# Routed experts in three passes of rounded heads and remainders, with the down products two experts behind

## Chip, core and metric

The kernel runs on one core of a Trainium2 chip. The metric is the time of one execution in microseconds (us) of device time, as the median of several runs.

## The reference, cut

Two transformer layers on x (2 x 1024 x 256). The change is in the feed-forward part of layer 0, a mixture of 64 experts, of which each token takes six:

```
scores = softmax(x @ w_router.T)
topw, topi = top_k(scores, 6)                  # weights made to sum to one
for each expert e:                             # 64 of them
    y_e = (silu(x @ wg[e]) * (x @ wv[e])) @ wo[e]
    out += combine[:, e, None] * y_e
out += shared expert (same form, swg, swv, swo)
```

wg and wv are 256 x 176, wo is 176 x 256 for each expert. All is float32.

## The kernel before

The stages run one after another: layer 0 attention, a stage that joins residuals, routes the tokens and computes the shared expert (the streamed stage, to about 848 us), the routed experts (`moe_experts`, L978, about 850 to 1173 us), the overflow tiles (`moe_overflow`), layer 1 attention, and the last feed-forward part (`layer1_ffn`, from about 2206 us).

Before the experts run, every token's row has been scattered by its slot into the table `slots` in memory: 256 rows for each expert, and rows beyond that in overflow tiles of 128. `moe_experts` goes through the 64 experts in 16 rounds of four (`QUAD`); the first and the last round are written out and the others are a loop, on every engine alike. For expert e:

- SyncE loads its 256 rows (`rows`, four buffers) and its weights: `wgv` (gate weights in columns 0 to 175, value weights in 192 to 367, so 2 x 368 columns a partition) and `wo` (2 x 256). Four experts are loaded ahead; the load of e + 4 is issued behind the store of e's result, which waits for `y_copied` (L1026).
- TensorE turns the rows (`turn`, four transposes into `x_ps`, L1069), VectorE copies them into `rowsT` (L1136), TensorE multiplies by `wgv` in three column blocks into `up_ps` (`expert_up`, L947), ScalarE makes silu of the gate part (L953, L954), VectorE multiplies by the value part (L959 to L961) into `hid`, TensorE multiplies by `wo` into `y_ps` (`expert_down`, L966, L967), ScalarE copies the result out (L1114) and SyncE stores it.
- TensorE's order in a round step is: up products of e, transposes of e + 1, down products of e - 1. `rowsT`, `up_ps`, `gate`, `hid` and `out` have two buffers, `x_ps` and `y_ps` one.
- GpSimd does nothing but fetch the first four overflow tiles once 32 experts are done (`load_over`, L970, a register load and five transfers a tile).

The products are float32 products: the compiler makes two TensorE instructions of each, so 12 records for the up products of an expert and 8 for the down products. Elsewhere in the kernel (layer 1 attention, `layer1_ffn`) products are made in three passes (`three_passes`, L145): each operand is split into a rounded head (ScalarE's copy into type float32r) and a remainder (a subtraction on VectorE or GpSimd), and head x head, head x remainder and remainder x head are added up.

Of the kernel before, what the change touches and what calls it, by code (L numbers as in the profile page):

```python
# [7 lines left out]
ALU = mybir.AluOpType  # L8
# [969 lines left out]
def moe_experts(nc, m, c, a, slots, wgv, wo, bufs, over_table, over_rows, over_first, over_loaded):  # L978

    NG4 = NE // QUAD  # L980
    with ExitStack() as ctx:
        l = Mem(nc, ctx)
        rows = l.sb("rows", [P, QUAD, 2, D])
        xT = l.sb("rowsT", [P, 2, DK, SLOTS])
        gate = l.sb("ex_gate", [P, 2, 2, SLOTS])
        hid = l.sb("ex_hid", [P, 2, 2, SLOTS])
        out = l.sb("ex_out", [P, 2, 2, D])
# [6 lines left out]
        d = sems(m, "ex", "padded rows_cleared x_turned x_copied up_done gate_done hid_done y_done y_copied")  # L994
# [5 lines left out]
        def rounds(eng, quad, first=0):  # L1000

            quad(0)
            with eng.Fori(1, NG4 - 1) as g:
                quad(g)
            quad(NG4 - 1)
# [6 lines left out]

        with nc.Block() as block:

            @block.sync
            def _(sp):
# [5 lines left out]

                def quad(g):
                    for b in range(QUAD):
                        e = g * QUAD + b
                        sp.wait_ge(d["y_copied"], e + 1)  # L1026
                        sp.dma_start(region[bass.ds(e, 1)].rearrange("o p t d -> p (o t) d"), out[:, b % 2]
                                     ).then_inc(stored[b % 2], 16)
                        if not is_last(g):
                            load(e + QUAD, b)  # L1030
                        else:
                            over(QUAD + b, b)

# [7 lines left out]
                quad(0)  # L1041
                with sp.Fori(1, NG4 - 1) as g:
                    quad(g)
                quad(NG4 - 1)
# [4 lines left out]
            def _(pool):  # L1049
                pool.wait_ge(d["rows_cleared"], 1)  # L1050
                pool.wait_ge(d["y_copied"], NE // 2)
                for b in range(QUAD):
                    u = QUAD + b
                    load_over(pool, a, slots, over_table, b, over_rows[:, u], wgv[:, u], wo[:, u], over_first)

            @block.tensor
            def _(pe):
                def turn(g, b):

                    e = g * QUAD + b  # L1060
                    if b < QUAD:
                        pe.wait_ge(r_loaded[b], g * 16 + 16)
                    else:
                        pe.wait_ge(r_loaded[0], g * 16 + 32)
                    if not (is_first(g) and b == 0):
                        pe.wait_ge(d["x_copied"], e)
# [1903 lines left out]
```

## Time and profile before

| | |
|---|---|
| median of three runs | 2366.43 us (2366.07 to 2373.8) |
| profiled execution, its own time | 2371.17 us |
| its span, first to last instruction | 2369.4 us |
| TensorE busy | 2051.6 us, 87% |
| VectorE, ScalarE, GpSimd busy | 56%, 48%, 29% |
| granted clock of TensorE, mean | 0.924 |

One execution was recorded on the chip; all times of rows are from its span's start. PE is TensorE, PEld its weight loads, DVE VectorE, ACT ScalarE, POOL GpSimd, SP SyncE (SPq: its queue of transfers). L947 is line 947 of the kernel; a line can be that of a helper. Matmuls are pipelined and their ends are modelled, so two records overlap, and what a matmul costs is read from the distance of starts. Spans on POOL are rough. Merged rows (x4) run from the first start to the last end. In brackets stands the idle time ahead of an instruction and what ended it.

### The profile page before, as it was taken

The numbers are of one execution on the slowest core, as the hardware profiler recorded it, in microseconds if no ns is written. First come the engines' busy times: TensorE is split into PE (matmuls) and PEld (weight loads), VectorE is DVE, ScalarE is ACT, GpSimd is POOL, SyncE is SP. The second block draws the span as 40 slices with busy tenths as digits, with TensorE's granted clock in tenths as the row PEclk, the third lists the DMA queues.
The fourth block names the chain that finished last, engine by engine and source line by source line (L and its number), as shares of the span: only waits on it lengthen the run. The fifth ranks groups of instructions, "written<-read, shape, count | busy, mean of one in ns | idle before, by whom it ended". The sixth has DMA issues, their size and how long they took to land. (4 is left out here: it accounts for less than half of the span.)

```text
span 2369.4 us, 39184 instructions
## 1 busy us (share of the span) xinstructions
PE 2051.6 (87%) x11006; PEld 1343.5 (57%) x11070; DVE 1323.3 (56%) x2945; ACT 1139.5 (48%) x2358; POOL 676.6 (29%) x771
## 2 busy tenths in 40 slices
PE   4887999999767679999847899999788999997698
PEld 1442233332245558888733467777654777775587
DVE  4776888887155644433326666666346555543433
ACT  0673577767633122222213467777334777772322
POOL 1221000000054500020034167777300566661100
PEclk7895899999977879999978999999899999998899
DMA  7943000000341147787632012111100011012000
GB/s 213 289 82 54 1 1 0 0 0 2 82 141 67 74 134 226 225 258 224 185 104 63 14 28 54 41 52 42 38 0 1 20 25 32 23 35 69 0 19 18
DMA packets 186848, 173.79 MB, mean 73 GB/s; under 512 B 20756, under 2 KB 171654, under 8 KB 185735
## 3 DMA queue, kind: packets, MB, share of 16 engines
q1 hardware_dynamic: 174662, 143.23, 22.0%
q0 software_dynamic: 10720, 29.44, 3.7%
q8 instruction: 45, 0.74, 0.1%
q14 instruction: 45, 0.36, 0.1%
q10 hardware_dynamic: 1376, 0.02, 0.0%
HBM read 96.15 MB, written 61.60 MB: 67 GB/s over the span
## 5 line engine op out<-in xcount | busy, mean ns | idle before, releaser
L2517 POOL TENSOR_TENSOR w_rest<-work,w_head 128x512 fp32r<-128x512 f32 (+3 forms) x384 | 395.2, 1041 | 225.0 <-ACT w_head L2474 220.8
L769 DVE TENSOR_REDUCE half_max<-m_ps 128x1 f32<-128x512 f32 x512 | 316.8, 684 | 53.4 <-PE m_ps L694 52.8
L2363 DVE TENSOR_REDUCE piece_max<-m_ps 128x1 f32<-128x512 f32 (+3 forms) x384 | 201.1, 549 | 204.7 <-PE m_ps L2290 161.5
L823 ACT ACTIVATE weights<-s_ps 128x512 f32<-128x512 f32 x512 | 266.4, 604 | 100.0 <-PE s_ps L709 100.0
L2470 ACT ACTIVATE work<-s_ps 128x512 f32<-128x512 f32 (+3 forms) x384 | 187.4, 488 | 101.7 <-PE s_ps L2318 77.3
L2474 ACT ACTIVATE w_head<-work 128x512 fp32r<-128x512 f32 (+3 forms) x384 | 201.3, 524 | 57.6 <-PE o_ps L2327 46.1
L694 PE MATMUL m_ps<-kT,qT 96*128 (+1 forms) x512 | 211.8, 416 | 6.7 <-DVE half_max L769 4.5
L709 PE MATMUL s_ps<-qT,kT 99*128 (+1 forms) x512 | 191.1, 385 | 7.3 <-ACT weights L823 7.3
L2327 PE MATMUL o_ps<-w_head,lat_head 128*128 128x512 f32 (+3 forms) x384 | 184.3, 480 | 1.6 <-POOL w_rest L2517 1.3
L947 PE MATMUL ex_up_ps<-rowsT,ex_wgv 128*128 128x256 f32 (+1 forms) x768 | 179.2, 384 | 4.6 <-DMA ex_wo<-in_L_ffn_wo_dram 3.7
L947 PEld LDWEIGHTS ex_up_ps<-rowsT,ex_wgv 128*128 128x128 f32 (+1 forms) x768 | 143.9, 188 | 28.7 <-issue 2.7
L1136 DVE COPY rowsT<-ex_x_ps 128x512 f32<-128x512 f32 x64 | 44.3, 692 | 182.2 <-PE ex_x_ps L1069 182.2
L709 PEld LDWEIGHTS s_ps<-qT,kT 99*128 (+1 forms) x512 | 49.0, 98 | 160.7 <-ACT weights L823 66.8
L2310 PE MATMUL s_ps<-q_head,k_head 128*128 128x512 f32 (+3 forms) x384 | 137.6, 358 | 1.5 <-DVE k_rest L2447 1.5
L721 PE MATMUL o_ps<-weights,v_now 128*32 128x512 f32 x1024 | 136.2, 604 | 0.0
L2327 PE MATMUL o_ps<-w_rest,lat_head 128*128 128x512 f32 (+3 forms) x384 | 133.7, 348 | 0.0
L2310 PE MATMUL s_ps<-q_rest,k_head 128*128 128x512 f32 (+3 forms) x384 | 133.6, 348 | 0.0
L2310 PE MATMUL s_ps<-q_head,k_rest 128*128 128x512 f32 (+3 forms) x384 | 133.2, 347 | 0.0
L2327 PE MATMUL o_ps<-w_head,lat_rest 128*128 128x512 f32 (+3 forms) x384 | 132.9, 346 | 0.0
L1442 POOL DMA_INDIRECT slots<-xn,slot x96 | 94.8, 988 | 104.2 <-DVE slot L1751 77.7
L859 POOL COPY v_now<-v 128x83 f32 (+1 forms) x64 | 16.0, 256 | 375.3 <-PE o_ps L721 370.0
L1913 PE MATMUL q_ps<-w_q,qaT 96*128 96x512 f32 x256 | 118.8, 615 | 4.5 <-DVE q_oth L2001 4.0
(380 smaller groups left out, 4193.4 us busy)
## 6 DMA issues: line engine op xcount, KB each, us to landing
slots<-zero SPq DMA_DIRECT2D x8, 3456.0 KB, 27.5
rows<-slots SPq DMA_DIRECT2D x64, 256.0 KB, 2.9
slots<-ex_out SPq DMA_DIRECT2D x64, 256.0 KB, 2.1
ex_wgv<-in_L_ffn_wg_dram SPq DMA_DIRECT2D x72, 176.0 KB, 2.8
ex_wgv<-in_L_ffn_wv_dram SPq DMA_DIRECT2D x72, 176.0 KB, 3.3
ex_wo<-in_L_ffn_wo_dram SPq DMA_DIRECT2D x72, 128.0 KB, 3.2
oT<-work SPq DMA_DIRECT2D x64, 128.0 KB
w_down<-l_inverse SPq DMA_DIRECT2D x32, 256.0 KB
```

The source lines that it names most:

```text
L694: pe.matmul(m_ps[:, BANK[u], :], q_g[0:QK0, g, j, qt * P:(qt + 1) * P], k_g[0:QK0, g, j, kh * 512:(kh + 1) * 512], start=True, stop=True). ...
L709: pe.matmul(s_ps[:, BANK[u], :], k_g[0:ROWS0, g, j, kt * P:(kt + 1) * P], q_g[0:ROWS0, g, j, qh * 512:(qh + 1) * 512], start=True, stop=Tr ...
L721: i = pe.matmul(o_ps[32 * j:32 * j + 32, :], v_now[:, kt, VW * j:VW * j + 32], w[:, s % 2 * 4 + j, :], start=kt == 0, stop=kt == TB - 1, s ...
L769: dve.tensor_reduce(half_max[:, u:u + 1], m_ps[:, BANK[u], :], AX.X, ALU.max).then_inc(max_done, 1)
L823: act.activation(w[:, s % 2 * 4 + j, :], s_ps[:, BANK[4 * s + j], :], ACT.Exp, scale=HD ** -0.5).then_inc(w_done, 1)
L947: i = pe.matmul(out[j][0:w], wgv[:, k, j * P:j * P + w], xT[:, k, :], start=k == 0, stop=k == DK - 1)
L2310: pe.matmul(s_ps[:, u, c0:512], ks[:, keys], qs[:, qh, c0:512], start=i == 0, stop=False)
L2327: x = pe.matmul(o_ps[:, qh, c0:512], ls[:, kt, :], ws[:, s % 3, c0:512], start=kt == 0 and i == 0, stop=s in LAST and i == 2)
L2363: dve.tensor_reduce(piece_max[:, qt, k0 // 512:k0 // 512 + 1], m_ps[:, r % 2, 0:n], AX.X, ALU.max).then_inc(d["max_done"], 1)
L2470: act.activation(w[:, s % 3, c0:512], s_ps[:, s % 3, c0:512], ACT.Exp, scale=SM1).then_inc(d["w_done"], 1)
L2474: act.activation(w_head[:, s % 3, c0:512], w[:, s % 3, c0:512], ACT.Copy).then_inc(d["w_head_done"], 1)
L2517: pool.tensor_tensor(w_rest[:, s % 3, c0:512], w[:, s % 3, c0:512], w_head[:, s % 3, c0:512], ALU.subtract).then_inc(d["w_rest_done"], 1)
```

## The change

The expert stage's up and down products become three-pass products. For each expert ScalarE writes the heads of `wgv`, `wo` and the hidden values, VectorE the head and the remainder of the turned rows and the remainder of the hidden values, GpSimd the remainders of `wgv` and `wo`. Heads and remainders of rows and up weights have two buffers, those of the down weights and hidden values four. The transposes and ScalarE's heads of the up weights run two experts ahead, the down products two behind (one ahead and one behind before). The load of e + 4 waits for the row transposes and both weight remainders of e instead of the store of e, and the store of e - 2 follows it in SyncE's queue. GpSimd fetches its four overflow tiles after rounds 8 to 11, one after each. The streamed stage, the overflow stage and all else stay.

```diff
-xT = l.sb("rowsT", [P, 2, DK, SLOTS])
+x_head, x_rest = l.sb("rowsT_head", [P, 2, DK, SLOTS], F32R), l.sb("rowsT_rest", [P, 2, DK, SLOTS], F32R)
+gv_head, gv_rest = l.sb("gv_head", [P, 2, DK, WC], F32R), l.sb("gv_rest", [P, 2, DK, WC], F32R)
+o_head, o_rest = l.sb("o_head", [P, QUAD, 2, D], F32R), l.sb("o_rest", [P, QUAD, 2, D], F32R)
+h_head, h_rest = l.sb("ex_hid_head", [P, QUAD, 2, SLOTS], F32R), l.sb("ex_hid_rest", [P, QUAD, 2, SLOTS], F32R)
...
+
+def exists(g, b):
+
+    return not (is_last(g) and b >= QUAD) and not (is_first(g) and b < 0)
...
+        def store(g, b):
+            e = g * QUAD + b
+            sp.wait_ge(d["y_copied"], e + 1)
+            sp.dma_start(region[bass.ds(e, 1)].rearrange("o p t d -> p (o t) d"), out[:, b % 2]
+                         ).then_inc(stored[b % 2], 16)
+
         def quad(g):
             for b in range(QUAD):
                 e = g * QUAD + b
-                sp.wait_ge(d["y_copied"], e + 1)
-                sp.dma_start(region[bass.ds(e, 1)].rearrange("o p t d -> p (o t) d"), out[:, b % 2]
-                             ).then_inc(stored[b % 2], 16)
+                sp.wait_ge(d["x_turned"], e + 1)
+                sp.wait_ge(d["gv_rested"], e + 1)
+                sp.wait_ge(d["o_rested"], e + 1)
                 if not is_last(g):
                     load(e + QUAD, b)
                 else:
                     over(QUAD + b, b)
+                if exists(g, b - 2):
+                    store(g, b - 2)
...
+        rounds(sp, quad)
+        store(NG4, -2)
+        store(NG4, -1)
+        for b in range(2):
+            sp.wait_ge(stored[b], 16 * NE // 2)
+
+    @block.gpsimd
+    def _(pool):
+        def rest_up(g, b):
+            e = g * QUAD + b
+            pool.wait_ge(d["gv_headed"], e + 1)
+            pool.tensor_tensor(gv_rest[:, b % 2].rearrange("p k n -> p (k n)"),
+                               wgv[:, b % QUAD].rearrange("p k n -> p (k n)"),
+                               gv_head[:, b % 2].rearrange("p k n -> p (k n)"), ALU.subtract
+                               ).then_inc(d["gv_rested"], 1)
+
+        def rest_down(g, b):
+            e = g * QUAD + b
+            pool.wait_ge(d["o_headed"], e + 1)
+            pool.tensor_tensor(o_rest[:, b % QUAD].rearrange("p k n -> p (k n)"),
+                               wo[:, b % QUAD].rearrange("p k n -> p (k n)"),
+                               o_head[:, b % QUAD].rearrange("p k n -> p (k n)"), ALU.subtract
+                               ).then_inc(d["o_rested"], 1)
+
+        def quad(g):
+            for b in range(QUAD):
+                if exists(g, b + 2):
+                    rest_up(g, b + 2)
+                if exists(g, b + 1):
+                    rest_down(g, b + 1)
+
+        rest_up(0, 0)
+        rest_up(0, 1)
+        rest_down(0, 0)
         quad(0)
-        with sp.Fori(1, NG4 - 1) as g:
+        with pool.Fori(1, NG4 // 2) as g:
+            quad(g)
+        for i in range(QUAD):
+            quad(NG4 // 2 + i)
+            load_over(pool, a, slots, over_table, i, over_rows[:, QUAD + i], wgv[:, QUAD + i], wo[:, QUAD + i], over_first)
+        with pool.Fori(NG4 // 2 + QUAD, NG4 - 1) as g:
             quad(g)
         quad(NG4 - 1)
-        for b in range(2):
-            sp.wait_ge(stored[b], 16 * NE // 2)
-
-    @block.gpsimd
-    def _(pool):
-        pool.wait_ge(d["rows_cleared"], 1)
-        pool.wait_ge(d["y_copied"], NE // 2)
-        for b in range(QUAD):
-            u = QUAD + b
-            load_over(pool, a, slots, over_table, b, over_rows[:, u], wgv[:, u], wo[:, u], over_first)
...
         def turn(g, b):
             e = g * QUAD + b
-            if b < QUAD:
-                pe.wait_ge(r_loaded[b], g * 16 + 16)
-            else:
-                pe.wait_ge(r_loaded[0], g * 16 + 32)
+            pe.wait_ge(r_loaded[b % QUAD], g * 16 + 16 * (b // QUAD + 1))
             if not (is_first(g) and b == 0):
-                pe.wait_ge(d["x_copied"], e)
...
         def project(g, b):
             e = g * QUAD + b
-            pe.wait_ge(w_loaded[b], g * LOADS + LOADS)
-            pe.wait_ge(d["x_copied"], e + 1)
+            pe.wait_ge(d["gv_rested"], e + 1)
+            pe.wait_ge(d["x_rested"], e + 1)
             if not (is_first(g) and b < 2):
                 pe.wait_ge(d["hid_done"], e - 1)
-            expert_up(pe, wgv[:, b], xT[:, b % 2], up(b % 2)).then_inc(d["up_done"], 1)
+            u = b % 2
+            for j in range(3):
+                cols = slice(j * P, min(WC, j * P + P))
+                i = three_passes(pe, up(u)[j][0:cols.stop - cols.start],
+                                 [(gv_head[:, u, k, cols], gv_rest[:, u, k, cols], x_head[:, u, k, :], x_rest[:, u, k, :])
+                                  for k in range(DK)])
+            i.then_inc(d["up_done"], 1)
         def down(g, b):
             e = g * QUAD + b
-            pe.wait_ge(d["hid_done"], e + 1)
+            u = b % QUAD
+            pe.wait_ge(d["h_rested"], e + 1)
+            pe.wait_ge(d["o_rested"], e + 1)
             if not (is_first(g) and b == 0):
                 pe.wait_ge(d["y_copied"], e)
             for t in range(2):
-                i = expert_down(pe, hid[:, b % 2], wo[:, b % QUAD], y_ps[:, t, :], t)
+                tokens = slice(t * P, t * P + P)
+                i = three_passes(pe, y_ps[:, t, :], [(h_head[:, u, k, tokens], h_rest[:, u, k, tokens], o_head[:, u, k, :],
+                                                     o_rest[:, u, k, :]) for k in range(2)])
             i.then_inc(d["y_done"], 1)
         def quad(g):
             for b in range(QUAD):
                 project(g, b)
-                if not (is_last(g) and b == QUAD - 1):
-                    turn(g, b + 1)
-                if not (is_first(g) and b == 0):
-                    down(g, b - 1)
+                if exists(g, b + 2):
+                    turn(g, b + 2)
+                if exists(g, b - 2):
+                    down(g, b - 2)
         pe.wait_ge(d["padded"], 1)
         turn(0, 0)
+        turn(0, 1)
         rounds(pe, quad)
+        down(NG4, -2)
...
     def _(act):
+        def head_up(g, b):
+            e = g * QUAD + b
+            act.wait_ge(w_loaded[b % QUAD], g * LOADS + LOADS * (b // QUAD + 1))
+            if not (is_first(g) and b < 2):
+                act.wait_ge(d["up_done"], e - 1)
+            act.activation(gv_head[:, b % 2].rearrange("p k n -> p (k n)"),
+                           wgv[:, b % QUAD].rearrange("p k n -> p (k n)"), ACT.Copy).then_inc(d["gv_headed"], 1)
+
+        def head_down(g, b):
+            e = g * QUAD + b
+            act.wait_ge(w_loaded[b % QUAD], g * LOADS + LOADS * (b // QUAD + 1))
+            if not (is_first(g) and b < QUAD):
+                act.wait_ge(d["y_done"], e - QUAD + 1)
+            act.activation(o_head[:, b % QUAD], wo[:, b % QUAD], ACT.Copy).then_inc(d["o_headed"], 1)
+
+        def head_hidden(g, b):
+            e = g * QUAD + b
+            act.wait_ge(d["hid_done"], e + 1)
+            if not is_first(g):
+                act.wait_ge(d["y_done"], e - QUAD + 1)
+            act.activation(h_head[:, b], hid[:, b % 2], ACT.Copy).then_inc(d["h_headed"], 1)
+
         def copy_out(g, b):
             e = g * QUAD + b
             act.wait_ge(d["y_done"], e + 1)
-            if not (is_first(g) and b < 2):
-                if b >= 0:
+            if b < 0:
+                act.wait_ge(stored[b % 2], g * 32 - 16)
+            elif not is_first(g):
+                act.wait_ge(stored[b % 2], g * 32)
             act.activation(out[:, b % 2], y_ps[:, :, :], ACT.Copy).then_inc(d["y_copied"], 1)
         def quad(g):
...
                 expert_gate(act, up(b % 2), gate[:, b % 2], d["gate_done"])
-                if not (is_first(g) and b == 0):
-                    copy_out(g, b - 1)
-
+                if exists(g, b + 2):
+                    head_up(g, b + 2)
+                if exists(g, b + 1):
+                    head_down(g, b + 1)
+                head_hidden(g, b)
+                if exists(g, b - 2):
+                    copy_out(g, b - 2)
+
+        act.wait_ge(d["padded"], 1)
+        head_up(0, 0)
+        head_up(0, 1)
+        head_down(0, 0)
         rounds(act, quad)
+        copy_out(NG4, -2)
...
@@ -1133,17 +1218,25 @@
             dve.wait_ge(d["x_turned"], e + 1)
             if not (is_first(g) and b < 2):
                 dve.wait_ge(d["up_done"], e - 1)
-            dve.tensor_copy(xT[:, b % 2], x_ps[:, :, :]).then_inc(d["x_copied"], 1)
+            dve.tensor_copy(x_head[:, b % 2], x_ps[:, :, :]).then_inc(d["x_headed"], 1)
+            dve.wait_ge(d["x_headed"], e + 1)
+            dve.tensor_tensor(x_rest[:, b % 2], x_ps[:, :, :], x_head[:, b % 2], ALU.subtract
+                              ).then_inc(d["x_rested"], 1)
         def quad(g):
             for b in range(QUAD):
                 e = g * QUAD + b
-                if not (is_last(g) and b == QUAD - 1):
-                    copy_in(g, b + 1)
                 dve.wait_ge(d["gate_done"], e * 2 + 2)
                 if not (is_first(g) and b < 2):
-                    dve.wait_ge(d["y_done"], e - 1)
+                    dve.wait_ge(d["h_headed"], e - 1)
+                    dve.wait_ge(d["h_rested"], e - 1)
                 expert_hidden(dve, up(b % 2), gate[:, b % 2], hid[:, b % 2]).then_inc(d["hid_done"], 1)
+                if exists(g, b + 2):
+                    copy_in(g, b + 2)
+                dve.wait_ge(d["h_headed"], e + 1)
+                if not is_first(g):
+                    dve.wait_ge(d["y_done"], e - QUAD + 1)
+                dve.tensor_tensor(h_rest[:, b], hid[:, b % 2], h_head[:, b], ALU.subtract).then_inc(d["h_rested"], 1)
...
+        copy_in(0, 1)
```

`three_passes` is not changed:

```
def three_passes(pe, out, terms):
    n = 0
    for a_head, a_rest, b_head, b_rest in terms:
        for a, b in ((a_head, b_head), (a_head, b_rest), (a_rest, b_head)):
            i = pe.matmul(out, a, b, start=n == 0, stop=n == 3 * len(terms) - 1)
            n += 1
    return i
```

## Rows read from the trace of the kernel before

**Rows 1.** Stretches: busy us of PE, PEld, DVE, ACT, POOL; clock, DMA share, GB/s

```profile
900.00:950.00 50.00, 50.00 (x253) 43.54 (x252) 21.26 (x44) 13.04 (x32) 0.00 (x0) 1.00 0.77 227
...
1030.00:1035.00 5.00, 4.34 (x22) 3.70 (x23) 1.13 (x3) 1.22 (x3) 1.61 (x3) 1.00 1.06 374
```

**Rows 2.** TensorE in order of time (start us, us), one expert of the middle

```profile
1003.75 0.60 PE L1069 MATMUL ex_x_ps<-ident,rows 128*128 128x128 f32 x4
...
1004.19 0.60 PE L966 MATMUL ex_y_ps<-ex_wo,ex_hid 128*128 128x256 f32 x2
...
1005.92 2.75 PE L947 MATMUL ex_up_ps<-rowsT,ex_wgv 128*128 128x256 f32 x12
...
1008.51 0.60 PE L1069 MATMUL ex_x_ps<-ident,rows 128*128 128x128 f32 x4
```

**Rows 3.** Same stretch, ScalarE and VectorE of the expert projected until 1008.51

```profile
1008.99 0.36 ACT L954 ACTIVATE ex_gate<-ex_up_ps 48x256 f32<-48x256 f32 x1
...
1009.87 0.42 DVE L959 TENSOR_TENSOR ex_hid<-ex_gate,ex_up_ps 64x256 f32<-64x256 f32 x1
...
1010.74 0.42 DVE L961 TENSOR_TENSOR ex_hid<-ex_gate,ex_up_ps 48x256 f32<-48x256 f32 x1
```

**Rows 4.** TensorE in order of time, second and last three-pass product of the end

```profile
2354.03 0.28 PE L154 MATMUL y_ps<-down_rest,hid_head 128*128 128x256 f32 x1
...
2365.30 0.28 PE L154 MATMUL y_ps<-down_head,hid_rest 128*128 128x256 f32 x1
```

**Rows 5.** Groups by shape, after 2150 us (busy us, mean ns | idle before, releaser)

```profile
L2839 DVE TENSOR_TENSOR hid_rest<-hid,hid_head 128x512 fp32r<-128x512 f32 x32 | 21.9, 686 | 0.4
L2800 ACT ACTIVATE hid_head<-hid 128x512 fp32r<-128x512 f32 x32 | 20.0, 625 | 4.1 <-DVE hid L2853 4.1
```

**Rows 6.** Groups by shape on GpSimd, whole run, same columns

```profile
L2517 POOL TENSOR_TENSOR w_rest<-work,w_head 128x512 fp32r<-128x512 f32 x192 | 253.3, 1321 | 202.4 <-ACT w_head L2474 202.1
...
L2517 POOL TENSOR_TENSOR w_rest<-work,w_head 128x256 fp32r<-128x256 f32 x64 | 48.2, 753 | 2.1
```

**Rows 7.** GpSimd and VectorE in order of time, two meetings in the second attention

```profile
1657.58 3.99 POOL L2517 TENSOR_TENSOR w_rest<-work,w_head 128x512 fp32r<-128x512 f32 x3
...
1659.38 1.04 DVE L2409 SCALAR_TENSOR_TENSOR x<-w_down,weight,x 128x256 f32<-128x256 f32 x1 [0.27 <-DMA w_down<-slots,slot]
...
1675.76 5.05 POOL L2517 TENSOR_TENSOR w_rest<-work,w_head 128x512 fp32r<-128x512 f32 x4
...
1677.68 3.42 DVE L2409 SCALAR_TENSOR_TENSOR x<-w_down,weight,x 128x256 f32<-128x256 f32 x1 [1.98 <-DMA w_down<-slots,slot]
```

**Rows 8.** GpSimd and VectorE in order of time, first projection stage

```profile
152.08 0.75 DVE L412 TENSOR_TENSOR rot_oth<-qkv_ps,rot 128x256 f32<-128x256 f32 x2
...
152.21 1.15 POOL L472 TENSOR_TENSOR rest<-val,stack 128x512 f32<-128x512 f32 x1 [2.90 <-ACT stack L520]
```

**Rows 9.** Order of time, TensorE at the first expert

```profile
856.33 5.49 PE L947 MATMUL ex_up_ps<-rowsT,ex_wgv 128*128 128x256 f32 x12 [1.62 <-DMA ex_wo<-in_L_ffn_wo_dram]
...
861.61 0.68 PE L1069 MATMUL ex_x_ps<-ident,rows 128*128 128x128 f32 x4
```

**Rows 10.** Order of time, end of the expert stage

```profile
1163.29 0.59 PE L966 MATMUL ex_y_ps<-ex_wo,ex_hid 128*128 128x256 f32 x2
...
1173.56 0.48 DVE L1262 MEMSET ov_hid<- 128x512 f32 x1 [8.10 <-PEq L1013]
```

**Rows 11.** GpSimd's transfers for the first two overflow tiles, order of time

```profile
1017.78 0.60 POOL L974 DMA_DIRECT2D orows<-slots  x1 [184.90 <-issue]
...
1021.20 0.55 POOL L974 DMA_DIRECT2D orows<-slots  x1 [0.16 <-issue]
```

**Rows 12.** SyncE's queue, first and last transfer of one round; stores of the page

```profile
1006.88 0.40 SPq L1027 DMA_DIRECT2D slots<-ex_out  x1
...
1009.71 0.34 SPq L935 DMA_DIRECT2D ex_wo<-in_L_ffn_wo_dram  x1
...
slots<-ex_out SPq DMA_DIRECT2D x64, 256.0 KB, 2.1
```

More of the change, by code:

```diff
@@ L993, in moe_experts @@
         stored = [m.sem(f"ex_stored{b}") for b in range(2)]
-        d = sems(m, "ex", "padded rows_cleared x_turned x_copied up_done gate_done hid_done y_done y_copied")
+        d = sems(m, "ex", "padded rows_cleared x_turned x_headed x_rested gv_headed gv_rested o_headed o_rested up_done "
+                 "gate_done hid_done h_headed h_rested y_done y_copied")
         region = slots[0:OVER0, :].rearrange("(e t p) d -> e p t d", p=P, t=2)
@@ L998, in up, with rounds @@
             return [up_ps[:, u, j, 0:SLOTS] for j in range(3)]
-        def rounds(eng, quad, first=0):
+        def rounds(eng, quad):
             quad(0)
@@ L1040, in _ @@
                     load(b, b)
-                quad(0)
-                with sp.Fori(1, NG4 - 1) as g:
-                    quad(g)
-                quad(NG4 - 1)
+                rounds(sp, quad)
+                store(NG4, -2)
+                store(NG4, -1)
                 for b in range(2):
@@ L1049, in _ @@
             def _(pool):
-                pool.wait_ge(d["rows_cleared"], 1)
-                pool.wait_ge(d["y_copied"], NE // 2)
-                for b in range(QUAD):
-                    u = QUAD + b
-                    load_over(pool, a, slots, over_table, b, over_rows[:, u], wgv[:, u], wo[:, u], over_first)
+                def rest_up(g, b):
[21 more added lines that the diff above has]
+                rest_down(0, 0)
+                quad(0)
+                with pool.Fori(1, NG4 // 2) as g:
[4 more added lines that the diff above has]
+                with pool.Fori(NG4 // 2 + QUAD, NG4 - 1) as g:
+                    quad(g)
+                quad(NG4 - 1)
             @block.tensor
@@ L1060, in turn @@
                     e = g * QUAD + b
-                    if b < QUAD:
-                        pe.wait_ge(r_loaded[b], g * 16 + 16)
-                    else:
-                        pe.wait_ge(r_loaded[0], g * 16 + 32)
+                    pe.wait_ge(r_loaded[b % QUAD], g * 16 + 16 * (b // QUAD + 1))
                     if not (is_first(g) and b == 0):
-                        pe.wait_ge(d["x_copied"], e)
+                        pe.wait_ge(d["x_rested"], e)
                     for k in range(DK):
@@ L1108, in copy_out @@
                     act.wait_ge(d["y_done"], e + 1)
-                    if not (is_first(g) and b < 2):
-                        if b >= 0:
-                            act.wait_ge(stored[b % 2], g * 32 + b // 2 * 16)
-                        else:
-                            act.wait_ge(stored[1], g * 32 - 16)
+                    if b < 0:
+                        act.wait_ge(stored[b % 2], g * 32 - 16)
+                    elif not is_first(g):
+                        act.wait_ge(stored[b % 2], g * 32)
                     act.activation(out[:, b % 2], y_ps[:, :, :], ACT.Copy).then_inc(d["y_copied"], 1)
```

## The prediction

> **What bounds the kernel now.** I first read the stretches of the expert stage [rows 1]: in 900 to 950 us TensorE is busy 50.0 of 50 us at a granted clock of 1.00 (the 2.4 GHz level), while VectorE has 21, ScalarE 13, GpSimd nothing, and the transfers take 0.77 of their engines. So TensorE alone sets this stage. Then TensorE in order of time [rows 2]: one expert is four transposes (1003.75 to 1004.19, 0.44 us), eight records of the down products (to 1005.92, 1.73 us) and twelve of the up products (to 1008.51, 2.59 us): 4.76 us without a gap, 0.216 us for each record of 256 columns. From the end of the first up products at 861.61 [rows 9] to that of the last at 1163.29 [rows 10] there are 63 experts, 4.789 us each: 63 x 4.755 and 2.1 us of waits, which lie where GpSimd fetches the overflow tiles [rows 1, 11].
>
> **TensorE after the change.** The final feed-forward stage already runs three-pass products of 256 columns with a new weight load each. From the row at 2354.03 to that at 2365.30 there are 94 steps [rows 4]: 0.120 us each. Up products: 3 column blocks x 2 x 3 passes = 18, 2.16 us. Down products: 2 x 2 x 3 = 12, 1.44 us. The transposes stay at 0.44. Sum 4.04 us for 4.76: at most 0.72 us an expert, 46 us in all, and only if all else fits into 4.04.
>
> **The other engines per expert.** ScalarE: both gates end 0.84 us after the up products (1008.99 + 0.36 - 1008.51) [rows 2, 3]. New are three copies. 128x512 takes 0.625 us [rows 5]; the up weights have 2 x 368 = 736 columns, between 0.63 (no dearer) and 0.90 (in proportion); I take 0.86, by the step from 48x256 at 0.36 [rows 3] to 128x512. With the old copy out (0.6, counted as 0.625): 0.84 + 0.86 + 3 x 0.63 = 3.6 us. VectorE: three products of the hidden values (1009.87 to 1010.74 + 0.42: 1.29 us [rows 3]), and copy and remainder of the rows and the hidden remainder at 0.686 each [rows 5]: 3.35 us. GpSimd: 512 columns 1.32 us, 256 columns 0.753 [rows 6], so 2.2 ns a column and 1.82 for 736 (1.90 in proportion); the pair 3.14 us, at most 3.22. SyncE issues the same six transfers in some 3.2 us (1006.88 to 1009.71 + 0.34) [rows 12]. All lie under 4.04, none by much.
>
> **The port of VectorE and GpSimd.** Here I see the danger. A product of VectorE with both inputs in SBUF started at 1677.68, took 3.42 us and ended at 1681.10, 0.29 us after GpSimd's group of four subtractions (1675.76 + 5.05 = 1680.81) [rows 7]: it stood through two whole further passes. Another, at 1659.38, ended at 1660.42, in the midst of a group of three that ran to 1661.57 [rows 7]: that one got in between two passes. A VectorE product with one input in PSUM runs beside GpSimd undisturbed: two of 256 columns took 0.75 us together across the start of a GpSimd pass [rows 8]. Of the new operations only the hidden remainder has both inputs in SBUF (the remainder of the rows reads PSUM), so it alone meets GpSimd; when let in it ends some 0.55 us after GpSimd's (0.29, and 0.26 more for 512 instead of 256 columns, 0.686 - 0.42 [rows 3, 5]).
>
> **One round laid out.** Time 0 is the end of expert e's up products, hand-overs 0.1 us each (an estimate). ScalarE's gates end at 0.84, the head of the up weights at 1.70, of the down weights at 2.3. GpSimd subtracts from 1.8 to 3.6 and, with no pause, to 4.85; then it idles until 4.06 + 1.8 = 5.86. VectorE makes hidden values, then copy and remainder of the rows, then asks for the hidden remainder at about 4.0, is shut out until 4.85 and ends at 5.40, which is 1.34 in the next round; from there 1.29 + 1.4 brings it to 4.0 again. The transposes that follow the next up products write the buffer which that row remainder empties, and stand at 4.04: just in time. ScalarE is done at 3.7. So the round closes on TensorE with next to no reserve at VectorE: I take 4.06 us. Were GpSimd's pair 1 us longer, the loop (transposes, down, up: 4.04 us over two rounds; VectorE's turn shifted by its last end) would grow by a third of that, until GpSimd's own sum with the let-in, 3.14 + 0.55 = 3.7, passes the round. Between 4.04 and 4.4 I call open. The load for e + 4 now waits for GpSimd's down remainder of e, at 0.8, and is read first at 8.9; the store is queued behind it and is ready at 3.7: neither bites. The waits on the down products two experts behind have two rounds of room.
>
> **Where rounds break.** (1) Start: weights are there at 856.33 [rows 9]; before the first product now come a copy (0.86), a subtraction (1.82) and two hand-overs: 859.2. The first products run at the lower clock level (1.2 GHz) as today (5.28 us for 12 records, 0.44 instead of 0.216 [rows 9]), so 18 x 0.24 = 4.3 us: end at 863.5, 1.9 later. (2) Filling: in the first rounds GpSimd has a backlog and works without pause, the first hidden remainder waits for its end (about 8.0 us after the first up products), and the hidden values of the next expert wait behind it: TensorE loses 2 to 7 us, I take 6. The first two rounds have no down products: -2 x 1.44. (3) The overflow loads on GpSimd: one tile took 1017.78 to 1021.20 [rows 11], 3.4 us, now four times between rounds. GpSimd is then 2.5 us behind, works without pause, and VectorE's hidden remainder is shut out for one to two pairs more; behind it stand hidden values and rows, for which TensorE and ScalarE wait until GpSimd runs dry. 0.5 us each if VectorE is let in between, up to 5 if not; I take 3.3, 13 in all. Today's 2.1 us of waits go. (4) End: today 10.3 us from the last up products to the first operation behind the stage (1163.29 to 1173.56) [rows 10], in which SyncE's last tile follows the last store. Afterwards the tile goes first, but two down products with their copies (2 x 1.44 and 2 x 0.63) and a head stand behind the last up products: last copy at about 8.2, issue 0.4 and landing 2.1 [rows 12], 0.5 to the next stage: 11.2.
>
> **Sum.** 863.5 + 63 x 4.06 (255.8) - 2.9 + 6 + 13 + 11.2 = 1146.6 for 1173.6: 27 us less. The profiled execution took 2371.17 us (span 2369.4), so 2344; the median of the three runs is 2366.43, 4.7 below that execution, so I predict 2366.4 - 27 = 2339.
>
> **Rivals.** (A) The forecast, 4.06 us a round with starved VectorE at the start and at four loads: own range 2328 to 2350. (B) VectorE is let in at every boundary, as at 1659.38: the filling costs 3 and the loads 0.5 each, 14 us less: 2325. For it speaks that row, against it the one at 1677.68. The Trainium skill, "SBUF — State Buffer", section "Who interferes with whom", has the loser blocked for the whole instruction of the other; by that rule one pass is the most that VectorE waits, which is this case; the wait through two further passes in [rows 7] disagrees. (C) GpSimd becomes the bound: its pair and the let-in would have to rise from 3.7 to 4.4. At that round 63 x 0.34 = 21 us more: 2360. Against it the narrow bounds of [rows 6]. (D) Transfers bind: their share of 0.77 at 4.76 us is 3.67 us of work an expert, 0.90 of a round of 4.06; if no more than 0.86 can be kept up, the round is 4.27 and the time 2352. Against it: 374 GB/s and a full share in 1030 to 1035 [rows 1]. (E) The slower side: also VectorE's operations with one input in SBUF take turns with GpSimd (three hidden products 1.29, row remainder and hidden remainder 0.55 each). The round is then 3.14 + 2.39 = 5.5 us, 63 x 1.47 = 93 us more: 2432. It decides against the change as soon as more than 1.6 us of VectorE's work per expert (4.76 - 3.14) takes turns; [rows 8] speak against it.
>
> **How the numbers follow.** Chances: A 0.58, B 0.18, C 0.12, D 0.08, E 0.04. A measurement of this kernel can tell about 0.5% from no change, 11.8 us, so "faster" ends at 2354.6: A nearly whole (0.55), B, half of D and a little of C give 0.80; within 0.5%, most of C, the rest of A and D: 0.14; slower: E and the tail of C, 0.06. The range runs from B's lower end, 2320, to C, 2360.
>
> **What would show it.** Right: three-pass up products 0.12 us apart, 4.06 us from one expert's gates to the next, GpSimd idle about 1 us a round, hidden remainders recorded at 1.4 us instead of 0.69 (their wait included) and row remainders at 0.69; holes of some us in TensorE at four places behind GpSimd's loads and in the first rounds. Wrong: a period above 4.2 with TensorE waiting for the row remainder (C, or E if the hidden products are longer than 0.42), for weights (D), or no holes at the loads (B). A granted clock below 1.00 inside the stage would spoil every term.

## The result, and the profile after

The changed kernel takes 2325.38 us (median of 8 runs, 2320.12 to 2333.82), the kernel before, timed beside it, 2370.16 (8 runs, 2366.07 to 2377.2): a ratio of 0.9815, 95% interval 0.9796 to 0.9834, 44.8 us less by the medians. The profiled execution took 2323.39 us, its span 2321.9, TensorE's mean granted clock 0.920.

| | before | after |
|---|---|---|
| TensorE busy | 2051.6 us, 87% | 2013.0 us, 87% |
| VectorE, ScalarE, GpSimd busy | 56%, 48%, 29% | 62%, 54%, 38% |
| expert stage begins (first memset) | 848.94 | 839.86 |
| expert stage, to the memset of the overflow stage | 324.6 us | 282.3 us |
| overflow stage, to the memset of `q_tok` | 50.3 us | 54.7 us |

The change is inside the expert stage, and 42.3 us of the 47.5 us between the two spans lie there. The earlier begin and the longer overflow stage don't belong to it: a second profile of the kernel before (b0, below) begins the stage at 838.02 and takes 54.6 us for the overflow stage, with an expert stage of 324.2. So stages are compared from here on; their begin wanders between 835 and 850 us over the executions profiled here.

Stretches of the changed kernel's expert stage (columns as in [rows 1], which they answer):

```profile
900.00:950.00 50.00, 50.00 (x425) 49.36 (x424) 48.44 (x76) 37.13 (x75) 37.99 (x26) 1.00 0.88 266
...
1010.00:1040.00 30.00, 29.34 (x249) 28.80 (x248) 28.47 (x42) 20.45 (x42) 28.63 (x25) 1.00 0.97 295
```

TensorE is still busy without a gap at a granted clock of 1.00 (the 2.4 GHz level), but VectorE went from 21.3 to 48.4 of 50 us: two engines are full now. Where loads run beside it (1010 to 1040) the transfers reach 295 GB/s, above the 266 of a plain round.

One round in order of time, first VectorE, then GpSimd (start us, us; [rows 3, 7] are of the same view):

```profile
979.75 0.42 DVE L959 TENSOR_TENSOR ex_hid<-ex_gate,ex_up_ps 64x256 f32<-64x256 f32 x1
...
980.62 0.42 DVE L961 TENSOR_TENSOR ex_hid<-ex_gate,ex_up_ps 48x256 f32<-48x256 f32 x1
981.07 0.69 DVE L1221 CAST rowsT_head<-ex_x_ps 128x512 fp32r<-128x512 f32 x1
981.80 0.69 DVE L1223 TENSOR_TENSOR rowsT_rest<-ex_x_ps,rowsT_head 128x512 fp32r<-128x512 f32 x1
982.40 1.37 DVE L1239 TENSOR_TENSOR ex_hid_rest<-ex_hid,ex_hid_head 128x512 fp32r<-128x512 f32 x1
983.81 0.42 DVE L959 TENSOR_TENSOR ex_hid<-ex_gate,ex_up_ps 64x256 f32<-64x256 f32 x1
...
986.46 1.38 DVE L1239 TENSOR_TENSOR ex_hid_rest<-ex_hid,ex_hid_head 128x512 fp32r<-128x512 f32 x1
```

```profile
980.21 1.78 POOL L1068 TENSOR_TENSOR gv_rest<-ex_wgv,gv_head 128x736 fp32r<-128x736 f32 x1 [1.04 <-ACT gv_head L1165]
981.95 1.28 POOL L1076 TENSOR_TENSOR o_rest<-ex_wo,o_head 128x512 fp32r<-128x512 f32 x1
984.25 1.78 POOL L1068 TENSOR_TENSOR gv_rest<-ex_wgv,gv_head 128x736 fp32r<-128x736 f32 x1 [1.02 <-ACT gv_head L1165]
```

A record starts when the engine asks, so it holds the wait for GpSimd. The hidden remainder asks at 982.40 in the midst of GpSimd's 512-column pass and is recorded at 1.37 us in place of 0.69: half of it is a wait. It ends 0.54 us after that pass (983.23), and VectorE goes on at once with the next expert's hidden values. GpSimd pauses about 1 us a round for the head of the up weights. From the remainder at 922.03 to the one at 998.51 there are 19 rounds, 4.025 us each.

Behind a GpSimd load (GpSimd, then VectorE):

```profile
1001.89 0.58 POOL L935 DMA_DIRECT2D ex_wo<-in_L_ffn_wo_dram  x1
1002.47 1.79 POOL L1068 TENSOR_TENSOR gv_rest<-ex_wgv,gv_head 128x736 fp32r<-128x736 f32 x1
1004.20 1.76 POOL L1076 TENSOR_TENSOR o_rest<-ex_wo,o_head 128x512 fp32r<-128x512 f32 x1
```

```profile
1002.56 2.26 DVE L1239 TENSOR_TENSOR ex_hid_rest<-ex_hid,ex_hid_head 128x512 fp32r<-128x512 f32 x1
```

Here VectorE asks as a 736-column pass begins, and at 1004.82 it is done, 0.56 us after that pass. The 512-column pass behind it takes 1.76 us instead of 1.28: it made room. What that costs TensorE stands in the waits of 870 to 1100 us (engine, line, waited for: us, times, longest), and for the filling in those of 855 to 870:

```profile
PE ex_x_ps L1111 <- DVE rowsT_rest L1223: 2.8, 4, 0.8
```

```profile
PE ex_x_ps L1111 <- DVE rowsT_rest L1223: 2.6, 2, 1.6
```

Four waits for four loads, 2.8 us in all, and 2.6 us for the filling. The end of the stage, to be set beside [rows 10]:

```profile
1118.28 0.60 ACT L1189 ACTIVATE ex_out<-ex_y_ps 128x512 f32<-128x512 f32 x1 [2.17 <-DMA slots<-ex_out]
...
1122.15 0.48 DVE L1356 MEMSET ov_hid<- 128x512 f32 x1 [8.26 <-PEq L1021]
```

### The profile page after: what moved, and what is told of

Same layout as the page of the kernel before. It is cut to its first block and busy times, and to the rows that moved or that the text cites. A ratio compares the mean times of both kernels' runs of the same rounds, so it can differ in the third digit from the quotient of the medians.

```text
span 2321.9 us, 41319 instructions
## 1 busy us (share of the span) xinstructions
PE 2013.0 (87%) x11646; PEld 1342.7 (58%) x11710; DVE 1448.0 (62%) x3073; ACT 1251.3 (54%) x2550; POOL 879.0 (38%) x899
## 5 line engine op out<-in xcount | busy, mean ns | idle before, releaser
L1068 POOL TENSOR_TENSOR gv_rest<-ex_wgv,gv_head 128x736 fp32r<-128x736 f32 x64 | 114.4, 1788 | 68.4 <-ACT gv_head L1165 68.3
L2381 PE MATMUL m_ps<-k_head,qT 128*128 128x256 bf16 (+3 forms) x358 | 112.9, 346 | 7.6 <-DVE piece_max L2457 5.3
L154 PE MATMUL ex_up_ps<-rowsT_head,gv_head 128*128 128x256 f32 (+1 forms) x384 | 108.2, 282 | 1.0 <-POOL gv_rest L1068 1.0
```

What stands on the lines that cost most here:

```text
L154: i = pe.matmul(out, a, b, start=n == 0, stop=n == 3 * len(terms) - 1)
```

## Experiments

All are edits of the changed kernel, apart from b0; the code is shown cut and shortened. The time measured is that of the expert stage (282.3 us in the changed kernel) in one profiled execution. In two executions of the kernel before, this stage differs by 0.4 us.

**b0: the kernel before, a second profile.**

> The kernel before, once more, for a second profile of it. In its first profile the expert stage began at 848.94 us and the overflow stage took 50.3 us (its memset to the memset of q_tok); the changed kernel and its four variants so far begin at 838.7 to 843.9 us and take 54.0 to 56.2 us there, though the change touches neither. Theory 1 (the two profiles of before and after fell differently): this profile begins at 839 to 844. Theory 2 (it belongs to the program): 848 to 850 again, and 50 to 51 us for the overflow stage.

The stage begins at 838.02, a little ahead of theory 1's 839 to 844, the overflow stage takes 54.6 us (1162.23 to 1216.80), the expert stage 324.2. Theory 1: both differences outside the stage are spread between executions.

**e1: the hidden remainder on GpSimd.**

```
 pool quad:   rest_up(g, b + 2); rest_down(g, b + 1)
+             rest_hidden(g, b)     # hid - h_head
 dve quad:
-             dve.tensor_tensor(h_rest[:, b], hid[:, b % 2], h_head[:, b], ALU.subtract)
```

> The changed kernel with the hidden remainder moved from VectorE to GpSimd, so that no VectorE instruction of a round has two inputs in SBUF. In the changed kernel's trace GpSimd spends 1.74 us on the 736-column pass and 1.26 on the 512-column one where nothing shares with it, and idles about 1 us a round while it waits for gv_head. Theory 1 (GpSimd becomes the bound, its waits close up): 1.74 + 1.26 + 1.26 = 4.26, a round of 4.3 to 4.5 in place of 4.03, the expert stage (first memset to the overflow stage's memset, 282.4 us) 17 to 30 us longer. Theory 2 (its wait for gv_head is part of a chain and stays): 5.2 a round, some 70 us longer. Theory 3 (VectorE's turn is what bounds the changed kernel): the round falls under 4.03 and the stage is shorter.

303.3 us, 21 longer: theory 1. GpSimd is busy 100.00 of 100 us between 900 and 1000, without a wait; its groups there (busy us, mean ns | idle before):

```profile
L1068 POOL TENSOR_TENSOR gv_rest<-ex_wgv,gv_head 128x736 fp32r<-128x736 f32 x24 | 42.4, 1766 | 0.0
L1086 POOL TENSOR_TENSOR ex_hid_rest<-ex_hid,ex_hid_head 128x512 fp32r<-128x512 f32 x24 | 30.8, 1282 | 0.0
```

This is the bound that rival C named, at 4.24 us a round (35 rounds from the remainder at 860.09 to the one at 1008.32). The longer rounds are 63 x 0.21 = 13 us of the 21; most of the rest are the four loads, which GpSimd now can't make up for: the hidden remainders at 1008.32 and 1015.69, on both sides of the first, are 7.37 us apart.

**e2: GpSimd without a pause.**

```
 pool rest_down:
+    pool.tensor_tensor(again, wo[:, b % QUAD], o_head[:, b % QUAD], ALU.subtract)
     pool.tensor_tensor(o_rest[:, b % QUAD], wo[:, b % QUAD], o_head[:, b % QUAD], ALU.subtract)
```

> The changed kernel with one more 512-column pass on GpSimd a round (the down weights' remainder once more, into a buffer that nobody reads), so that GpSimd works without a pause: 1.74 + 1.26 + 1.26 = 4.26 us of its own a round. Hand-over theory (VectorE's instruction with two inputs in SBUF is let in at the end of whatever GpSimd pass is running): each hidden remainder is recorded at no more than 1.8 + 0.69 = 2.5 us, GpSimd stretches by 0.69 once a round, 4.26 + 0.69 = 4.95, a round of 4.95 to 5.1 and a stage 58 to 70 us longer. Shut-out theory (the prediction's price for the filling and the loads: VectorE is let in only when GpSimd stops): hidden remainders recorded at 4.3 us and more, two passes at least inside most of them, a round of 5.5 or more and a stage over 90 us longer.

344.6 us, 62 longer, as the hand-over theory has it; but that the total fits is luck, as there are two kinds of round. Plain rounds take 4.68 us, less than that theory's 4.95, and in them each hidden remainder takes 2.0 us: it is let in at the first boundary between two passes. Behind each of the four loads one is shut out, for 11.41, 7.29, 9.43 and 7.68 us. Behind the first load, GpSimd and then VectorE in order of time:

```profile
1025.60 1.75 POOL L1069 TENSOR_TENSOR gv_rest<-ex_wgv,gv_head 128x736 fp32r<-128x736 f32 x1
1027.29 1.30 POOL L1079 TENSOR_TENSOR again<-ex_wo,o_head 128x512 fp32r<-128x512 f32 x1
...
1035.71 1.25 POOL L1079 TENSOR_TENSOR again<-ex_wo,o_head 128x512 fp32r<-128x512 f32 x1
1036.93 1.70 POOL L1082 TENSOR_TENSOR o_rest<-ex_wo,o_head 128x512 fp32r<-128x512 f32 x1
1041.29 1.76 POOL L1069 TENSOR_TENSOR gv_rest<-ex_wgv,gv_head 128x736 fp32r<-128x736 f32 x1 [2.66 <-ACT gv_head L1171]
```

```profile
1026.10 11.41 DVE L1245 TENSOR_TENSOR ex_hid_rest<-ex_hid,ex_hid_head 128x512 fp32r<-128x512 f32 x1
```

It asks at 1026.10, lets eight passes end (the last at 1036.96) and gets in with the ninth, behind which GpSimd would have run dry. Behind the fourth load VectorE gets in only when GpSimd has stopped. So both theories have their case, and each of e6 and e7 takes one suspect away.

**e3: two passes of the up products.**

```
-    i = three_passes(pe, up(u)[j], [(gv_head, gv_rest, x_head, x_rest) for k in range(DK)])
+    for k in range(DK):
+        pe.matmul(up(u)[j], gv_head[:, u, k, cols], x_head[:, u, k, :], ...)
+        i = pe.matmul(up(u)[j], gv_rest[:, u, k, cols], x_head[:, u, k, :], ...)
```

> The changed kernel without one of the three passes of the up products: the weights' heads by the rows' remainders are left out of the result, all splits stay. TensorE's own round falls by 6 x 0.120 = 0.72, from 4.03 to 3.31. Theory 1 (the next bound is GpSimd with VectorE's turn, 1.74 + 1.26 + 0.69 = 3.69, ScalarE at 3.6 beside it): a round of 3.7 to 3.9, the stage 8 to 21 us shorter than 282.4. Theory 2 (TensorE alone binds, everything else has room): 3.3, the stage 45 us shorter. Theory 3 (the transfers, 260 to 280 GB/s in the expert slices, already set the pace): no change, within 4 us.

284.0 us, 1.7 longer: the time of theory 3, by another road. Its plain rounds are within the 3.7 to 3.9 us of theory 1 (the remainders at 918.78 and 930.15 are three rounds apart, 3.79 each), with TensorE no longer full and VectorE full, and 282 GB/s moved:

```profile
900.00:1000.00 100.00, 92.31 (x740) 86.70 (x741) 96.80 (x157) 78.75 (x160) 80.44 (x57) 1.00 0.94 282
```

But behind the loads hidden remainders of 3.54, 5.13, 5.10 and 5.10 us stand, and the gain is lost there:

```profile
1017.55 5.13 DVE L1240 TENSOR_TENSOR ex_hid_rest<-ex_hid,ex_hid_head 128x512 fp32r<-128x512 f32 x1
```

**e4: the four loads in a row.**

```
 for i in range(QUAD):
-    quad(NG4 // 2 + i)
     load_over(pool, ..., i, ...)
+for i in range(QUAD):
+    quad(NG4 // 2 + i)
```

> The changed kernel with the four overflow loads that GpSimd issues (3.2 us each) one right after another ahead of one quad, not one behind each of four quads. In the changed kernel they cost TensorE 0.7 us each, 2.8 in all. Theory 1 (a load takes GpSimd's time, and about 2.5 us of it are covered by what GpSimd has done ahead): 4 x 3.2 - 2.5 = 10.3 us lost once, in one gap, the stage 7 to 8 us longer. Theory 2 (the prediction's: every load costs its whole 3.3 and the shut-out behind it, wherever it stands): no difference between the two places. Theory 3 (the loads cost by their traffic, not by GpSimd): the rows or weights of the experts come late behind them, TensorE waits for a DMA and not for gv_rested, and the stage is longer by under 3 us.

289.5 us, 7.2 longer: theory 1. No hidden remainder is asked for while GpSimd catches up (994.67 to 1000.59), so this run says nothing on the shut-out. One wait of TensorE, for GpSimd, took the place of four:

```profile
PE ex_up_ps L154 <- POOL gv_rest L1068: 8.9, 1, 8.9
```

**e5: loads on SyncE, stores ahead of the last loads.**

```
-    pool: load_over(pool, a, slots, over_table, i, ...)      # behind quads 8 to 11
+    sp:   load_over(sp, a, slots, over_table, i, ...)        # the same places
 sp last quad:
-    over(QUAD + b, b); store(g, b - 2)
+    store(g, b - 2); over(QUAD + b, b)
```

> The changed kernel with the four overflow loads of the middle issued on SyncE's queue instead of GpSimd's, at the same four places, and in the last quad with the store of a finished expert ahead of the overflow load. In the changed kernel's trace TensorE waits 2.8 us for the four GpSimd loads, and ScalarE's copy of the last expert waits 2.17 us in the tail for a store that stands behind the last overflow load. Theory 1 (both are paid where the trace shows them): the stage falls from 282.4 to 277 to 278 us. Theory 2 (SyncE's queue delays the experts' own loads behind each overflow load, some 0.9 MB): TensorE waits for weights instead, the stage is between 0 and 5 us longer.

280.7 us, 1.6 shorter: of theory 1 a third. TensorE's waits for row remainders from 880 to 1095 us are 0.3 us, and ScalarE's last copy starts at 1114.74 in place of 1118.28, the stage having begun at the same time. But from the end of that copy to the end of the stage 5.2 us pass instead of 3.3. The last store stands behind the last overflow load in both kernels, but here it is issued 0.9 us behind it (1114.46, 1115.37) instead of 3.8 (1115.08, 1118.90), and it takes 4.8 us to land; no store of the end took over 3.1 in the changed kernel. The median of five runs is 2315.8 us, ratio 0.9798 (0.9775 to 0.9822).

**e6: e2 with the loads on SyncE.**

> The kernel with one more GpSimd pass a round, its four overflow loads moved to SyncE's queue. With the loads on GpSimd that kernel ran a round of 4.68 us with hidden remainders of 2.0, each let in at the first boundary between two passes, but behind each load one remainder of 7.3 to 11.4 us, past five to eight passes; its stage took 344.6. Theory 1 (VectorE is shut out only when GpSimd comes back late from something with its next inputs ready): no remainder over 2.1 us in the loops, 63 x 4.68 + 28 = 323 us. Theory 2 (the shut-out comes by itself while GpSimd has no pause): remainders of 7 us and more are still there, the stage near 345.

320.1 us. Theory 1: sixty hidden remainders, all from the third expert on up to the last two, lie between 1.97 and 2.01 us; those between 900 and 1100 us:

```profile
L1252 DVE TENSOR_TENSOR ex_hid_rest<-ex_hid,ex_hid_head 128x512 fp32r<-128x512 f32 x43 | 85.6, 1991 | 0.0
```

By itself, GpSimd working without pause shuts nobody out.

**e7: e6 with GpSimd 3 us late at four places.**

```
 pool: quad(NG4 // 2 + i)
+      for j in range(3):
+          pool.tensor_tensor(late[:, 3 * i + j], still, still, ALU.subtract)
```

> The same kernel (one more GpSimd pass a round, loads on SyncE), with three GpSimd passes of 400 columns (some 1.0 us each, into a buffer nobody reads) at each of the four places where the loads stood. Theory 1 (what matters is that GpSimd is late by 3 us, whatever it did): a remainder of 5 us or more behind each of the four bursts, as behind the loads. Theory 2 (it is the issue of transfers by GpSimd): remainders stay at 2.5 us or under, and each burst costs its own 3.1 us, 12 us over the kernel without bursts.

328.9 us, 8.8 longer than e6 for four bursts of 2.92 us; the longest hidden remainder is 2.33. Theory 2, though a burst costs 2.2 us and not the 3.1 expected: being late is not the cause either. In all these runs VectorE was shut out only where GpSimd had just issued transfers.

**e8: e3 with the loads on SyncE.**

> The kernel with two passes of the up products (the weights' heads by the rows' remainders left out), and in addition the four overflow loads of the middle on SyncE's queue. With the loads on GpSimd its steady round was 3.78 us, VectorE busy 96.8% of it, but hidden remainders of 3.5 to 5.1 us behind the loads, and the stage took 284.0. Theory 1 (the shut-out behind GpSimd's loads is what took the shorter round back): 63 x 3.78 + 28 = 266 us, no remainder over 1.7 us in the loops. Theory 2 (the loads cost 0.7 us each there too, the rest was lost elsewhere): 281. In both the steady round stays at 3.7 to 3.8, not 3.31: VectorE's loop with its wait for GpSimd's 512-column pass is the next bound behind TensorE.

266.2 us: theory 1, to a fifth of a microsecond. No remainder is over 1.67 us, the round stays at 3.8, TensorE is busy 92.32 of 100 us and VectorE 96.75: with its wait for GpSimd VectorE is the next bound behind TensorE.

**e9: the down products one expert behind.**

```
 pe, act, sp quads:
-    down(g, b - 2) / copy_out(g, b - 2) / store(g, b - 2)
+    down(g, b - 1) / copy_out(g, b - 1) / store(g, b - 1)
```

> The changed kernel with the down products one expert behind the up products, as before, not two (the copy of the result and the store follow). In the changed kernel's trace a hidden remainder ends some 4.87 us behind the up products it belongs to (gates, hidden products, row splits, and its wait for GpSimd's 512-column pass). TensorE has 0.44 + 1.44 + 2.16 + 0.44 = 4.48 us of other work between. Theory 1: it waits 0.4 us a round, 4.4 in place of 4.03, the stage 20 to 28 us longer. Theory 2 (the phase of VectorE and GpSimd shifts until the remainder is let in earlier, 4.2 us behind): no change, within 5 us.

306.3 us, 24 longer: theory 1. From 880 to 1070 us TensorE waits for hidden remainders:

```profile
PE ex_y_ps L154 <- DVE ex_hid_rest L1234: 14.8, 23, 0.7
```

So the distance of two experts is worth 24 of the 42 us.

**e10: the down weights' remainder on VectorE.**

```
 pool quad:
-    rest_down(g, b + 1)
 dve quad, ahead of the hidden remainder:
+    dve.tensor_tensor(o_rest[:, b + 1], wo[:, b + 1], o_head[:, b + 1], ALU.subtract)
```

> The changed kernel with the remainder of the down weights (512 columns) on VectorE, not GpSimd. In the changed kernel VectorE is busy 97% of a steady round of 4.03 us, of which some 0.69 is the hidden remainder's wait; GpSimd is left with 1.74 us. Theory 1 (VectorE becomes the bound): 1.27 + 1.38 + 0.69 + 0.69 = 4.03 without any wait, and with a wait of 0 to 1.1 us for GpSimd's 736-column pass 4.1 to 5.1 a round; 4.5, the stage 30 us longer (4 to 67). Theory 2 (the wait it loses pays for the work it gains, phases settle): within 4 us of 282.4.

276.6 us, 5.7 *shorter*: neither theory's time. Its groups from 900 to 1000 us:

```profile
L1218 DVE TENSOR_TENSOR o_rest<-ex_wo,o_head 128x512 fp32r<-128x512 f32 x26 | 17.7, 681 | 0.0
L1236 DVE TENSOR_TENSOR ex_hid_rest<-ex_hid,ex_hid_head 128x512 fp32r<-128x512 f32 x25 | 17.1, 684 | 0.0
```

VectorE does one operation more and is as busy as before (96.83 of 100 us): the 0.69 us that it waited for GpSimd is what the new one costs. GpSimd has 1.78 us a round left, and the two no longer meet in a plain round. The last hidden remainder starts 268.3 us after the stage's begin instead of 273.3; between the tenth and the 34th expert, where no load runs, a round takes 3.97 us in place of 4.03, and over the four loads TensorE waits 0.8 us, not 2.8. One execution of it took 2324.6 us, its stage beginning 6.9 us later than in the changed kernel's profile.

**e11: only the loads on SyncE.**

> The changed kernel with the four overflow loads of the middle on SyncE's queue, and nothing else; the last quad's order as in the changed kernel. With the stores ahead of the overflow loads as well, the last up products were some 3 us earlier, but the stage was only 1.7 us shorter, since the last store then stood behind an overflow load. Theory 1 (the order of the last quad cost 1.5 to 2 us there): a stage of 279 to 279.5. Theory 2 (the end of the stage is set by the transfers in either order): 280.5 to 281.

279.0 us, 3.3 shorter: theory 1, the order of the last quad had cost e5 1.6 us. The last copy starts 275.0 us after the stage's begin, 274.8 in e5 and 278.4 in the changed kernel: the loads alone brought it forward. The median of six runs is 2323.1 us, ratio 0.9812 (0.9782 to 0.9842). Both e5 and e11 beat the changed kernel by the stage; by the whole time their intervals overlap that of the change, since 2 to 3 us in 2325 are less than the runs are apart.

## Why the prediction came out as it did

The prediction was 27 us less, 2339; measured were 44.8 us less, 2325.4, inside the range and outside the forecast's own 2328 to 2350. It is rival B's time.

**TensorE's round** held. Up products start 0.12 us apart; 4.025 us a round for the predicted 4.06, which is 2 us in 63 rounds. TensorE's own round is shorter than the 4.04 worked out, 3.97 at most (e10, where VectorE doesn't wait for GpSimd). The 0.05 on top lie at the four transposes, which wait for VectorE's row remainder: from 900 to 995 us they start 0.123 us apart on the mean, 0.109 in e10. VectorE's ring only just closes, as the prediction had it for its 0.02.

**The other engines** came near. GpSimd's passes take 1.78 and 1.28 us (1.82 and 1.32 expected), its pause 1.0 us (about 1), the hidden remainder is recorded at 1.37 (1.4), row remainders at 692 ns (0.69). It asks 0.45 us into the 512-column pass (0.4 laid out) and ends 0.54 us after it (0.55).

**Start and end.** From the begin of the stage to the end of the first up products 13.8 us passed; the prediction had 14.6. The end took 11.8 us (last up products 1110.34, memset 1122.15) for 11.2; not priced was the 2.17 us wait of the last copy for a store. That copy ends 8.5 us behind the up products all the same, for 8.2, so other parts of its chain were shorter than priced.

**The step that failed** is the price of starved VectorE: 6 us for the filling and 13 for the loads. Measured are 2.6 and 2.8. (e11, which takes the loads off GpSimd, is 3.3 us shorter.) The prediction took from [rows 7] the row at 1677.68, which waited through two further passes, and held that GpSimd working without pause does this. e6 refutes it as a rule: a GpSimd without any pause lets VectorE in at the first boundary sixty times, and e7 refutes it for a GpSimd that is late. In the filling GpSimd issued no load, and nobody was shut out: the longest remainder of the first four experts, at 869.34, took 1.67 us. At the loads the shut-out was there to be had: the same loads cost e3 and e2 remainders of 3.5 to 11.4 us, and e8 shows their price in a kernel with a shorter TensorE round, 284.0 - 266.2 = 17.8 us or some 4.4 each, above the 3.3 that the prediction took. The changed kernel was spared it: its longest remainder is 2.26 us. So rival B's number came out, but its reason, that VectorE is let in at every boundary, does not hold behind GpSimd's loads in e2 and e3; that the loads were cheap here was in part luck.

Why it was spared, the runs show only in part. In the changed kernel, where VectorE was let in behind a load (1002.56, 1019.58, 1036.52, 1053.46), the head for the pass after the next came 0.03 to 0.23 us after the boundary, since ScalarE's heads follow TensorE's pace. In e3, whose shorter rounds let ScalarE run ahead, it had been there 0.4 to 1.2 us at the boundaries that VectorE missed. That would fit a GpSimd which, once it has issued a transfer, keeps the turn as long as the input of the pass after the next is there. Three boundaries do not fit. In e3 VectorE got in at 1001.31 although that input was there. Behind e2's fourth load it was passed over at 1101.37 and at 1105.57, although the head came 0.08 and 5.5 us later (GpSimd, then VectorE):

```profile
1101.37 1.29 POOL L1082 TENSOR_TENSOR o_rest<-ex_wo,o_head 128x512 fp32r<-128x512 f32 x1
...
1105.57 1.25 POOL L1082 TENSOR_TENSOR o_rest<-ex_wo,o_head 128x512 fp32r<-128x512 f32 x1
1111.15 1.76 POOL L1069 TENSOR_TENSOR gv_rest<-ex_wgv,gv_head 128x736 fp32r<-128x736 f32 x1 [4.34 <-ACT gv_head L1171]
```

```profile
1099.69 7.68 DVE L1245 TENSOR_TENSOR ex_hid_rest<-ex_hid,ex_hid_head 128x512 fp32r<-128x512 f32 x1
```

So what decides between the two stays open. [rows 7] can't decide it: GpSimd had issued a transfer just ahead of both meetings there, the one that let VectorE in and the one that didn't:

```profile
1656.61 0.95 POOL L2527 DMA_INDIRECT w_down<-slots,slot  x1
...
1674.79 0.95 POOL L2527 DMA_INDIRECT w_down<-slots,slot  x1 [0.15 <-ACT w_head L2474]
```

The Trainium skill, "GPSIMD Engine Reference", offers a possible cause: by section "4. When to use GPSIMD" a pair of GpSimd's cores makes the descriptors of the transfers it issues, and by section "2.1 Instruction dispatch" each core begins its share of the next instruction as soon as it is through with its own. If two cores were behind the other six after a load, no moment would be left between passes in which all are idle, until a wait brings them into step. That would go with e6, e7 and e8, but the changed kernel let VectorE in at the first boundary behind a load (1004.20) without a wait of GpSimd; no run here looks at single cores, so it is argued and not shown.

The Trainium skill, "SBUF — State Buffer", section "Who interferes with whom", has the loser blocked for the whole instruction of the other; read so, VectorE waits for one pass at most. The changed kernel agrees (2.26 - 0.69 = 1.57 us of wait beside a pass of 1.79), and so do e6 and e7; the eight passes of e2 and the three of e3 behind loads don't.

**Sum.** Against the forecast's stage of 297.7 us (848.94 to 1146.6) the measured one is 15.4 shorter: loads 10.2, filling 3.4, rounds 2.2, start 0.7, end -0.6, together 15.9, half a microsecond more than there is.

**The other rivals.** C did not come: GpSimd pauses. e1, which is bound by GpSimd, costs the 21 us priced for C, but by another sum: 4.24 us a round and not 4.4, the rest mostly from the loads. D did not: 266 GB/s in a plain round, 295 beside loads, and e5 moved 306 (1010 to 1040); from 870 to 1100 us TensorE shows no wait for weights, ScalarE's heads three, 1.7 us in all. E did not: hidden products stay at 423 ns and row remainders at 692 beside GpSimd's passes.

## What to carry to other kernels

A wait that is seen once among many rows is a case, not a rule: before it is priced into every round, look at what stands right ahead of it (here a transfer issued by the same engine) and whether that stands ahead of yours. When the bound engine gets shorter, look for the engine that is full only because of its waits: VectorE was full at 4.03 us with 0.69 of waiting in it, and moving one operation *onto* it (e10) made the stage shorter, because the wait went. Where it can be had, issue transfers from a queue whose engine has nothing to compute: SyncE took the same four loads for 0.3 us of TensorE's time instead of 2.8.

## What the runs showed of the hardware that was not expected

- Behind GpSimd's own issue of transfers a VectorE operation with both inputs in SBUF can be passed over at boundary after boundary: 11.41 us through eight GpSimd passes (e2), 5.1 us through three (e3). With the transfers on SyncE's queue the same GpSimd work lets it in each time (1.99 us, e6).
- A let-in costs GpSimd less than the operation takes: its 512-column pass is stretched from 1.28 to 1.76 us by a VectorE operation of 0.69, so the round of e2 and e6 is 4.68 us, where 1.74 + 1.26 + 1.26 + 0.69 = 4.95 was expected.
- The expert stage of the kernel before can begin 11 us apart in two executions (848.94 and 838.02) while its own length agrees to 0.4 us: small edits are better read from their stage than from the whole time.
